# A four-layer kernel on one core: fp8 rounding in smaller groups, ScalarE scaling ahead, x first in the DMA queue and zero matmuls around its transposes

## The chip, the core and the metric

The kernel runs on one core of one Trainium2 chip, as one program of hand-ordered instruction streams for five engines: TensorE (matmuls and transposes, into PSUM), VectorE, ScalarE, GpSimd and SyncE (which here only starts DMAs). The metric is the device time of one execution in microseconds, as the median of several runs. Engines meet through semaphores alone, and each engine runs its own list strictly in order, so an instruction that waits holds up everything behind it in its list.

## What is computed

x is 8 batches of 256 tokens of 128 features, float32. Four sublayers follow each other, each with a residual and a layer norm:

```python
x = layernorm(x + gla(x))        # gated linear attention, 8 heads, scan over tokens
x = layernorm(x + ffn_fp8(x))    # one 128x128 matmul, x and weight rounded to fp8 (e4m3)
x = layernorm(x + spike_attn(x)) # q,k,v through 4 spiking steps, then softmax attention, 16 heads
x = layernorm(x + moe(x))        # 2 shared and 16 routed experts, the top 2 by a softmax router

def quant_fp8(x):
    amax = max(abs(x))                       # over the whole tensor, all batches
    scale = min(448 / max(amax, 1e-12), 448)
    return clip(x * scale, -448, 448).astype(float8_e4m3fn), 1 / scale
```

The scale of the second sublayer needs the maximum over all 8 batches, so nothing of sublayers 2 to 4 can start before sublayer 1 is done for the last batch.

## The kernel before

The work is tiled by batch (256 tokens, two chunks of 128). Every engine's list has the same five stages. `begin` loads x in four DMAs of two batches (semaphores `x0_in`), turns it with TensorE (`x_transposes`, L263), copies it out with ScalarE (`take_xTa`, L781), multiplies it with the gate weights (`gate_inputs`, L272) and makes the decays of all batches; then batch 0 follows. `batch(b)`, seven times, is sublayer 1 for one batch, and closes batch b-1. `fill` closes batch 7 (`gate_sum`, L1350; `residual`, `normal`), takes the maximum (`maximum`, `scale_of`), and brings sublayers 2 and 3 into motion. `step(i)` for i = 2 to 7 is a software pipeline over batches: attention of batch i, the fp8 layer of batch i+2, the projection of batch i-1 and the experts of batch i-2 run in one step. `drain` finishes batches 6 and 7.

The fp8 rounding is `quantize` (L1233), five VectorE operations: scale and clip, pick the exponent bits out of the 32-bit word, turn them into a large power of two, add it, subtract it again. `quant(n, b0, b1)` runs it over one batch, then three, then four, in `fill` between the other steps of the chain; its working tiles lie in `gT`, a buffer of sublayer 1. TensorE turns the result (`quantised`, L461), ScalarE copies it (`take_q8T`), TensorE multiplies (`ffn`), VectorE adds bias and residual (`take_ffn`, `ffn_sum`), GpSimd makes the reciprocal root (`inverse_ffn`), VectorE normalises (`ffn_end`, L1444). Then TensorE turns it (`turn_x2`) and projects (`query_key`, L483; `value`), ScalarE reads it out (`take_qk`, L904), VectorE thresholds it (`over`, L1457, three times, and `spikes_qk`), ScalarE masks the keys (`masks`, L915), TensorE makes scores (`score`, L440), ScalarE exponentials (`exps`, L863), TensorE sums values (`values`, L455). VectorE turns the sums back (`turn`, `attend`, `turn_back`), TensorE projects (`project`, L496).

`idle(n)` issues n matmuls whose result nobody reads, at places where TensorE would wait. `Chain` puts a semaphore between dependent VectorE operations: `link` counts, `meet` waits. Bank 5 of PSUM is shared by `turn_x2`, `query_key`, `value`, `project` and the fp8 layer in the steps, which is why `project` waits for `qk_sb`, ScalarE's `take_qk`.

## Time and profile before

| what | value |
|---|---|
| median of 3 runs | 291.93 us (291.39 to 292.24) |
| profiled execution | 292.15 us, span 290.4 us |
| TensorE busy | 263.3 us, 91% of the span |
| VectorE busy | 216.1 us, 74% |
| ScalarE busy | 177.6 us, 61% |
| GpSimd busy | 110.6 us, 38% |
| mean granted TensorE clock | 0.988 |
| chain that ended last | TensorE 71%, VectorE 14%, issue 5%, ScalarE 4% |

The span runs from the first to the last instruction; the time of a run is a little longer. Busy shares are averages over all stages, so they don't tell which engine a stage waits for. PE stands for TensorE, PEld for its weight loads, DVE for VectorE, ACT for ScalarE, POOL for GpSimd and SP for SyncE; L12 is line 12 of the kernel.

### The profile page before, as it was taken

Reading aid. Unit: us, or ns where it says so; the run is one execution under the profiler, and the core shown is the slowest. Engines: PE = TensorE matmul, PEld = TensorE weight load, DVE = VectorE, ACT = ScalarE, POOL = GpSimd, SP = SyncE. Lnnn points to the kernel's source line nnn. Section 1 sums busy time; section 2 is a strip of 40 time slices with the busy share of each in tenths; the row PEclk is TensorE's granted clock in tenths of the full one; section 3 lists DMA queues with packets and bytes.
Section 4 is the critical chain, followed back from the end, with each engine's and each line's share of the span. In section 5 each row is a group of like instructions: output and inputs, shape, how many; then the busy total and the mean of one; then the engine's idle time right before and its main releaser. Section 6 shows DMA issues by size and latency. Waiting matters only on the chain.

```text
span 290.4 us, 6795 instructions
## 1 busy us (share of the span) xinstructions
PE 263.3 (91%) x2473; PEld 170.0 (59%) x2473; DVE 216.1 (74%) x678; ACT 177.6 (61%) x335; POOL 110.6 (38%) x185
## 2 busy tenths in 40 slices
PE   2998999999999998767698899999999999999992
PEld 1574766767666684323344457667676766657772
DVE  0576674856748466569976999999999999857984
ACT  3785556445464553002789987978799787964340
POOL 5006082552816432110312234455435455431543
PEclk9999999999999999999689999999999999999999
DMA  6920000000000000000000000000000000000001
GB/s 175 370 85 2 1 20 21 0 20 3 18 20 2 18 3 2 0 0 0 2 1 2 1 2 2 18 2 2 20 0 21 3 18 2 1 20 1 0 20 36
DMA packets 7056, 6.84 MB, mean 24 GB/s; under 512 B 832, under 2 KB 5824, under 8 KB 7024
## 3 DMA queue, kind: packets, MB, share of 16 engines
q1 hardware_dynamic: 7024, 6.42, 7.1%
q8 instruction: 20, 0.33, 0.5%
q14 instruction: 12, 0.10, 0.1%
HBM read 5.37 MB, written 1.05 MB: 22 GB/s over the span
## 4 chain that ended last, share of the span: by engine, by line
PE 71%; DVE 14%; issue 5%; ACT 4%; POOL 3%; DMA 2%; SPq 0%; POOLq 0%; DVEq 0%; ACTq 0%
PE bank L517 9%; PE bank L360 9%; PE bank L455 8%; PE bank L542 6%; PE pair L393 4%; PE pair L440 3%; PE bank L416 3%; PE bank L329 3%; PE pair L397 3%; PE bank L347 3%; PE bank L483 2%; PE bank L315 2%; ACT ee L863 2%; PE bank L496 2%; PE bank L424 2%
## 5 line engine op out<-in xcount | busy, mean ns | idle before, releaser
L863 ACT ACTIVATE ee<-pair 128x1024 f32<-128x1024 f32 x64 | 63.4, 1025 | 2.7 <-PE pair L440 2.6
L455 PE MATMUL bank<-ee,va 128*32 128x256 f32 x512 | 35.2, 393 | 0.0
L517 PE MATMUL bank<-x3T,wup 128*128 128x256 f32 x128 | 34.6, 400 | 0.0
L360 PE MATMUL bank<-xT,amat 128*128 128x256 f32 x128 | 31.7, 385 | 0.2 <-ACT amat L803 0.2
L517 PEld LDWEIGHTS bank<-x3T,wup 128*128 128x128 f32 x128 | 22.2, 189 | 8.7 <-issue 6.7
L360 PEld LDWEIGHTS bank<-xT,amat 128*128 128x128 f32 x128 | 23.5, 190 | 5.9 <-issue 3.4
L1094 POOL TENSOR_TENSOR toT<-lpT,cst 32x1024 bf16<-32x1024 bf16 x14 | 26.5, 1910 | 1.3 <-PE pair L381 0.5
L1399 DVE TENSOR_TENSOR pp<-pair,dd 128x512 f32<-128x512 f32 x24 | 16.3, 681 | 13.9 <-PE pair L393 10.5
L830 ACT ACTIVATE gT<-bank 128x512 f32<-128x512 f32 x32 | 19.1, 598 | 11.1 <-PE bank L360 10.9
L1081 POOL TENSOR_SCALAR rstd<-mv 128x2 f32<-128x2 f32 x8 | 1.8, 225 | 52.4 <-DVE mv L1382 52.4
L455 PEld LDWEIGHTS bank<-ee,va 128*32 128x32 f32 x512 | 13.5, 111 | 13.1 <-issue 5.8
L872 ACT ACTIVATE th<-bank 128x256 f32<-128x256 f32 x32 | 12.2, 383 | 9.1 <-PE bank L517 8.8
L1254 DVE SCALAR_TENSOR_TENSOR xa<-rs,mv,rstd 128x128 f32<-128x128 f32 x16 | 16.7, 1085 | 1.1 <-POOL rstd L1082 1.1
L440 PE MATMUL pair<-qn,km 32*128 32x256 bf16 x256 | 15.2, 281 | 2.7 <-ACT ee L863 1.9
L1462 DVE SCALAR_TENSOR_TENSOR n<-cur,n 128x512 bf16<-128x512 f32 (+1 forms) x32 | 17.5, 546 | 0.1
L1370 DVE TENSOR_TENSOR rs<-bank,xs 128x256 f32<-128x256 f32 x8 | 3.4, 424 | 18.2 <-PE bank L347 18.2
L1081 POOL TENSOR_SCALAR ars<-amv 128x2 f32<-128x2 f32 x8 | 2.2, 278 | 37.3 <-DVE amv L1431 37.3
L393 PE MATMUL pair<-gT,xT 128*128 128x512 f32 x32 | 16.3, 595 | 0.0
L915 ACT ACTIVATE km<-kn,cst 128x256 bf16<-128x256 bf16 x32 | 14.2, 504 | 2.5 <-DVE qn L1471 2.5
L1554 DVE SCALAR_TENSOR_TENSOR ha<-th,bank 128x256 f32<-128x256 f32 x32 | 13.1, 410 | 2.7 <-ACT th L872 2.7
L884 ACT ACTIVATE cB<-bank 128x512 f32<-128x512 f32 x16 | 9.6, 600 | 6.8 <-PE bank L530 6.8
L838 ACT ACTIVATE dd<-pair 128x512 f32<-128x512 f32 x24 | 13.5, 605 | 0.0
(230 smaller groups left out, 600.6 us busy)
## 6 DMA issues: line engine op xcount, KB each, us to landing
gT<-x_dram SPq DMA_DIRECT2D x4, 256.0 KB, 4.5
xs<-x_dram SPq DMA_DIRECT2D x8, 128.0 KB, 2.3
out_dram<-yo SPq DMA_DIRECT2D x7, 128.0 KB, 1.8
wup<-wup_dram SPq DMA_DIRECT2D x1, 640.0 KB, 6.3
wqT<-wqT_dram SPq DMA_DIRECT2D x1, 512.0 KB, 5.6
wkT<-wkT_dram SPq DMA_DIRECT2D x1, 512.0 KB, 6.4
wdn<-wdn_dram SPq DMA_DIRECT2D x1, 320.0 KB, 6.7
wqkvo<-wqkvo_dram SPq DMA_DIRECT2D x1, 256.0 KB, 5.7
```

The source lines that it names most:

```text
L360: ins = nc.tensor.matmul(bank[5 - r % 2][:, k * S:(k + 1) * S], amat[:, 2 * r + k, :], xT[:, b % 2, 0:S], start=True, stop=True)
L393: ins = nc.tensor.matmul(bank[n % 2][:, :], xT[:, par, first:first + P], gT[:, par, :, P * u + half_:P * u + P], start=True, stop=True)
L440: ins = nc.tensor.matmul(bank[q][:, c * S:(c + 1) * S], km[32 * q:32 * q + 32, i % 2, g, c * P:(c + 1) * P], qn[32 * q:32 * q + 32, i % 2, ...
L455: ins = nc.tensor.matmul(bank[4][32 * q:32 * q + 32, (g // 2) * S:(g // 2 + 1) * S], flat[:, first:first + 32], ee[:, g % 2, q, c, :], sta ...
L517: ins = nc.tensor.matmul(bank[bk][:, n * S:(n + 1) * S], wup[:, k, n, :], x3T[:, mm % 2, :], start=True, stop=True)
L542: return nc.tensor.matmul(bank[bk][:, c * P:(c + 1) * P], src[:, k, c * P:(c + 1) * P], wdn[:, k, :], start=(k == 0), stop=(k == NBLK - 1))
L830: nc.scalar.activation(gT[:, b % 2, 2 * r:2 * r + 2, :], bank[5 - r % 2][:, :].rearrange("p (h t) -> p h t", h=2), ACT.Copy).then_inc(g_sb, 1)
L863: nc.scalar.activation(ee[:, g % 2, 2 * half_:2 * half_ + 2].rearrange("p q c t -> p (q c t)"), pair[half_][:, :], ACT.Exp, scale=1.0 / (S ...
L1094: nc.gpsimd.tensor_tensor(toT[32:64, c], lpT[32:64, b * 2 + c, :].unsqueeze(1).to_broadcast([32, H, P]), head_of[32:64].unsqueeze(2).to_br ...
L1254: ins = V.scalar_tensor_tensor(to(c), r[:, c:c + 1, :], mvb[:, c, 0:1], rs_[:, 1, c:c + 1].unsqueeze(2).to_broadcast([P, 1, D]), ALU.subtr ...
L1399: V.tensor_tensor(pp[:, u], bank[n % 2][:, :].rearrange("p (h t) -> p h t", h=H), dd[:, u], ALU.mult).then_inc(p_sb, 1)
L1462: return V.scalar_tensor_tensor(to[:, lo:hi], cur[:, lo:hi], thr[n], before[:, lo:hi], ALU.is_gt, ALU.add)
```

## The change

1. DMA queue: behind the identity and the first x load go two new small loads (the gate weights' 8 columns straight into `wgp`, and the first 8 columns of `rows`), then the other three x loads; the rest of `cst`, `wvg` and what follows come later, the rest of `rows` behind `esel`.
2. TensorE's `begin`: 14 zero matmuls of 256 columns before the identity is awaited, 4 after each x load's transposes. VectorE runs `sums_frame` ahead of `constants`.
3. `scale_of` loses the lower and upper limits (a column of ones in `amax` bounds the maximum from below); `rounded` works without the clip, with the exponents picked as 16-bit words into bf16.
4. Rounding in six groups of 1, 1, 2, 1, 2, 1 batches. ScalarE scales all but the first (`scale_x`). Five groups are rounded in `fill`, the sixth in `step(4)`.
5. The lists of all engines are put in a new order in `fill`, in the steps and in `drain`; `n0` is a new float32 tile for the first threshold.

```diff
@@ sync
             for k in range(B // 2):
                 sp.dma_start(xg(k), ...).then_inc(x0_in[k], 16)
                 if k == 0:
-                    sp.dma_start(wvg[:], a["wvg"]).then_inc(wvg_in, 16)
-                elif k == 1:
-                    sp.dma_start(cst[:, P:], a["cst"][:, P:]).then_inc(cst2_in, 16)
-            sp.dma_start(rows[:], a["rows"]).then_inc(c_in, 16)
+                    sp.dma_start(wgp[:, 0:H], a["wvg"][:, H * DV:]).then_inc(wg_in, 16)
+                    sp.dma_start(rows[:, 0:H], a["rows"][:, 0:H]).then_inc(c_in, 16)
+            sp.dma_start(cst[:, P:], a["cst"][:, P:]).then_inc(cst2_in, 16)
+            sp.dma_start(wvg[:], a["wvg"]).then_inc(wvg_in, 16)
@@ tensor, begin
+                first_idle(14)
                 for k in range(B // 2):
                     x_transposes(k)
+                    more_idle(4)
@@ tensor, fill
                 idle(9)
                 score(0, 0)
+                idle(9)
+                score(0, 1)
                 pe.wait_ge(vv_sb, 1)
                 turn_x2(1)
-                score(0, 1)
                 values(0, 0)
+                query_key(1)
+                score(0, 2)
+                values(0, 1)
+                pe.wait_ge(q8_sb, 3)
                 pe.wait_ge(f_rd, 2)
                 quantised(2, 7)
-                query_key(1)
                 ffn(2, 7)
-                score(0, 2)
-                values(0, 1)
+                pe.wait_ge(f_rd, 3)
+                quantised(3, 7)
                 score(0, 3)
...
@@ tensor, step
                 values(i, 0)
+                score(i, 2)
...
                 project(cc)
                 turn_weights(mm, bank_b(mm))
-                score(i, 2)
                 up(mm, 2, bank_a(mm))
...
-                score(i, 3)
...
                 up(mm, 4, bank_b(mm))
+                score(i, 3)
                 if front:
                     pe.wait_ge(vv_sb, bb + 1)
+                    pe.wait_ge(q8_sb, (4, 5, 5, 6)[ff - 4])
                     quantised(ff, 5)
@@ scalar
+            def scale_x(n):
+                b0, b1 = quant_of(n)
+                act.wait_ge(scale_sb, 2)
+                act.wait_ge(qy_sb, n)
+                nc.scalar.activation(scaled_x(n), xa[:, b0 * C:b1 * C, :], ACT.Copy, scale=sx[:, 2:3]).then_inc(qy_sb, 1)
@@ scalar, fill
                 take_q8T(0, 7)
+                scale_x(1)
                 take_x2T(0)
+                scale_x(2)
                 take_qk(0)
                 take_q8T(1, 7)
+                scale_x(3)
                 masks(0, 0)
-                exps(0, 0, 0)
                 for g in range(1, QG):
                     masks(0, g)
+                exps(0, 0, 0)
...
+                take_q8T(3, 7)
+                scale_x(4)
                 exps(0, 3, 0)
...
@@ scalar, step
                 tanh(mm, 1, bank_b(mm))
+                exps(i, 1, 1)
                 if back:
                     take_qk(bb)
-                exps(i, 1, 1)
+                exps(i, 2, 0)
                 take_weights(mm, bank_b(mm))
-                exps(i, 2, 0)
...
+                if i == 4:
+                    scale_x(5)
@@ vector
-                ch(V.tensor_scalar(y, src, scale, FP8_MAX, ALU.mult, ALU.min))
-                ch(V.tensor_scalar(m.bitcast(U32), y.bitcast(U32), 0x7F800000, None, ALU.bitwise_and))
-                ch(V.tensor_scalar(m, m, 2.0 ** -6, 1.5 * 2.0 ** 20, ALU.max, ALU.mult))
-                ch(V.scalar_tensor_tensor(y, y, -FP8_MAX, m, ALU.max, ALU.add))
+                ch(V.tensor_scalar(e.bitcast(U16), y.bitcast(U16)[:, :, 1::2], 0x7F80, None, ALU.bitwise_and))
+                ch(V.tensor_scalar(m, e, 2.0 ** -6, 1.5 * 2.0 ** 20, ALU.max, ALU.mult))
+                ch(V.tensor_tensor(y, y, m, ALU.add))
                 return V.tensor_tensor(dst, y, m, ALU.subtract)
-                ch(V.tensor_scalar(s[:, 0:1], s[:, 1:2], 1e-12, None, ALU.max))
-                ch(V.reciprocal(s[:, 1:2], s[:, 0:1]))
-                ch(V.tensor_scalar(s[:, 2:3], s[:, 1:2], FP8_MAX, FP8_MAX, ALU.mult, ALU.min))
+                ch(V.reciprocal(s[:, 0:1], s[:, 1:2]))
+                V.tensor_scalar(s[:, 2:3], s[:, 0:1], FP8_MAX, None, ALU.mult).then_inc(scale_sb, 1)
+                dve.wait_ge(scale_sb, index)
@@ vector, fill
+                gate_sum(B - 1, 1)
                 gate_sum(B - 1, 0)
-                gate_sum(B - 1, 1)
...
-                quant(0, 0, 1)
+                quant(0)
...
                 ffn_end(0)
-                quant(1, 1, 4)
+                quant(1)
...
                 lif0.link(over(1, 0, 2))
+                lif0.meet()
+                lif0.link(over(2, 0, 2))
                 take_ffn(1, 7)
                 lif0.meet()
-                lif0.link(over(2, 0, 2))
+                spikes_qk(0)
                 sums1 = Chain(dve, k_a, 1, 2)
                 sums1.link(ffn_sum(1))
-                lif0.meet()
-                spikes_qk(0)
                 take_v(0)
...
                 ffn_end(1)
-                quant(2, 4, B)
+                quant(2)
+                quant(3)
...
+                quant(4)
+                ffn_end(2)
...
@@ vector, step
                     sums.link(ffn_sum(ff))
+                if i == 4:
+                    quant(5)
@@ vector, drain
                 gated(one, 4, 3)
+                hidden(one, 4, 3)
                 route_begin(two)
...
                 last.link(route_less())
-                hidden(one, 4, 3)
```

## Rows read from the trace of the kernel before

**Rows 1.** Window: start:end, length; PE, PEld, DVE, ACT, POOL busy; granted clock; DMA
```profile
189.00:250.00 61.00, 61.00 (x601) 41.04 (x604) 57.03 (x206) 50.62 (x93) 29.27 (x54) 1.00 0.03 8
```
**Rows 2.** Timeline of the prologue: start, length, engine, line, operation, tiles, [idle before <-releaser]
```profile
6.52 3.09 PE L263 MATMUL pair<-cst,gT 128*128 128x128 f32 x12 [1.44 <-DMA gT<-x_dram]
...
7.67 3.16 ACT L781 ACTIVATE xTa<-pair 128x512 f32<-128x512 f32 x3 [1.49 <-PE pair L263]
...
12.03 0.60 ACT L787 ACTIVATE zT<-bank 128x512 f32<-128x512 f32 x1 [1.20 <-PE bank L272]
```
**Rows 3.** Timeline, last batch, scale and first rounding (its first and last of five)
```profile
115.58 0.42 DVE L1355 TENSOR_TENSOR t<-bank,el 128x256 f32<-128x256 f32 x1 [0.77 <-PE bank L339]
...
122.74 0.15 DVE L1245 TENSOR_SCALAR sx<-sx 128x1 f32<-128x1 f32 x1
...
123.40 0.34 DVE L1237 TENSOR_SCALAR gT<-xa,sx 128x256 f32<-128x256 f32 x1
...
124.89 0.42 DVE L1241 TENSOR_TENSOR q<-gT 128x256 bf16<-128x256 f32 x1
```
**Rows 4.** Timeline, second rounding and the first thresholds
```profile
130.66 0.96 DVE L1238 TENSOR_SCALAR gT<-gT 128x768 uint32<-128x768 uint32 x1
...
131.66 0.56 DVE L1239 TENSOR_SCALAR gT<-gT 128x768 f32<-128x768 f32 x1
...
132.24 0.84 ACT L904 ACTIVATE cur<-bank,cols 128x256 f32<-128x256 f32 x2 [1.22 <-PE bank L483]
...
134.12 0.42 DVE L1461 TENSOR_SCALAR n<-cur 128x512 bf16<-128x512 f32 x1
```
**Rows 5.** Timeline of ScalarE: first mask of the fill, first exponentials of the steps
```profile
137.47 0.51 ACT L915 ACTIVATE km<-kn,cst 128x256 bf16<-128x256 bf16 x1 [2.50 <-DVE qn L1471]
...
163.94 1.94 ACT L863 ACTIVATE ee<-pair 128x1024 f32<-128x1024 f32 x2
```
**Rows 6.** Waits of ScalarE in 137 to 166: us in total, times, longest
```profile
ACT cur L904 <- PE bank L483: 1.9, 2, 1.4
ACT ee L863 <- PE pair L440: 1.2, 3, 0.5
```
**Rows 7.** Windows of one microsecond, first and last around the seven with a lower clock
```profile
139.00:140.00 1.00, 0.00 (x0) 0.00 (x0) 0.72 (x3) 1.00 (x3) 0.85 (x1) 1.00 0.00 0
...
146.00:147.00 1.00, 1.00 (x15) 0.33 (x14) 0.00 (x0) 0.69 (x2) 0.00 (x0) 0.50 0.00 0
```
**Rows 8.** Page: GB/s in 40 slices of 7.26 us; ScalarE's copies of 128x512
```profile
GB/s 175 370 85 2 1 20 21 0 20 3 18 20 2 18 3 2 0 0 0 2 1 2 1 2 2 18 2 2 20 0 21 3 18 2 1 20 1 0 20 36
...
L830 ACT ACTIVATE gT<-bank 128x512 f32<-128x512 f32 x32 | 19.1, 598 | 11.1 <-PE bank L360 10.9
```
**Rows 9.** Lines L263 and L278: duration ns min/median/max, first and last start, form
```profile
L263 PE MATMUL pair<-cst,gT x16: 421/421/477, 4.0 to 9.2; 128*128 128x128 f32 x16
...
L278 PE MATMUL bank<-cst,zT x4: 272/273/330, 12.7 to 13.1; 128*128 128x128 f32 x4
```
**Rows 10.** Chain that ended last: start, us, what (slow stretch, then at full clock)
```profile
142.26 1.86 PE bank L455 x16
...
144.46 1.81 PE bank L483 x4
...
155.12 1.00 PE bank L455 x16
156.12 1.06 PE bank L483 x4
...
208.77 1.92 PE bank L517 x8
```
**Rows 11.** Window of step 4, columns as in rows 1
```profile
197.90:214.99 17.09, 17.09 (x167) 11.44 (x167) 16.46 (x62) 14.38 (x27) 8.51 (x16) 1.00 0.03 10
```
**Rows 12.** Timeline of step 4: ScalarE's copies of queries and keys
```profile
202.89 0.84 ACT L904 ACTIVATE cur<-bank,cols 128x256 f32<-128x256 f32 x2 [0.48 <-PE bank L483]
```
**Rows 13.** Timeline of the drain: TensorE turns the last routing weights
```profile
278.08 0.27 PE L524 MATMUL bank<-identb,comb 128*48 128x128 bf16 x2 [0.42 <-POOL comb L1129]
```

More of the change, by code:

```diff
@@ L257, in _, with first_idle, more_idle @@
         def _(pe):
-            pe.wait_ge(cst_in, 16)
+            def first_idle(n):
+                pe.wait_ge(warm_sb, 1)
+                for _ in range(n):
+                    nc.tensor.matmul(bank[6][:, 0:2 * P], warm[:, 0:P], warm[:], start=True, stop=True)
+                pe.wait_ge(cst_in, 16)
+            def more_idle(n):
+                for _ in range(n):
+                    nc.tensor.matmul(bank[6][:, 0:2 * P], warm[:, 0:P], warm[:], start=True, stop=True)
             def x_transposes(k):
@@ L1794, in step @@
                 rest.link(means(cr, cbn))
-                if back:
-                    lif.meet()
-                    lif.link(over(2, 0, 2))
+                gated(mm, 2, bank_a(mm))
                 rest.meet()
@@ L1804, in step @@
                     spikes_qk(bb)
-                hidden(mm, 2, bank_a(mm))
-                if back:
                     take_v(bb)
-                    dve.wait_ge(vv_sb, bb + 1)
-                    lif.link(over(0, 2, 3))
                 project_b(cc)
@@ L1820, in step @@
                     take_ffn(ff, 5)
+                if back:
+                    lif.meet()
+                    lif.link(over(1, 2, 3))
+                if front:
                     sums = Chain(dve, k_a, ff, 2)
                     sums.link(ffn_sum(ff))
+                if i == 4:
+                    quant(5)
+                if front:
+                    sums.meet()
+                    sums.link(means(qy, abn))
                 if back:
@@ L1875, in drain @@
                 route.end()
-                attention_sum(two)
-                hidden(one, 0, 7)
+                gated(one, 0, 7)
                 rest = Chain(dve, k_c, two, 1)
@@ L1880, in drain @@
                 rest.link(means(cr, cbn))
+                hidden(one, 0, 7)
                 rest.meet()
```

196 lines of the change are left out of this document (103 added, 93 removed).

## The prediction

> **What bounds the kernel now.** I read the page first, then stage windows, the chain, and timelines of three places. The page shows TensorE busy 91% of 290.4 us, VectorE 74%, ScalarE 61%; averages, so the stages come next. In the windows [rows 1] TensorE fills all 61.00 us of 189 to 250 (the steps). So the steps are bound by TensorE, and reordering its matmuls there wins only what a switch between kinds costs; the slack is where the page's slices show TensorE below 9 tenths: in the prologue (0 to 13), in the fill between the first layer and the steps (115 to 163), and in the drain.
>
> In the prologue [rows 2] TensorE waits for the second x load, issued at 2.10 and used at 6.52; twelve transposes run to 9.61; three ScalarE copies, 3.16 us, run back to back from 7.67 to 10.83; the last gate matmul needs the last copy, and the gates leave PSUM at 12.03. So that stretch is: landing, four transposes, three copies, one gate matmul.
>
> In the fill the chain is one of latencies. VectorE alone runs from 122.7 to 125.3 (scale, first rounding [rows 3]), and from 130.0 to 134.2 it rounds three batches, while the currents that it should threshold, read out by ScalarE from 132.24 for 0.84, are there at 133.08 [rows 4]. The first threshold starts at 134.12, the last of that round ends at 137.44, and only then can ScalarE mask. From 137.47 ScalarE is nearly the bound: it reaches the steps' first exponentials at 163.94 [rows 5], and its waits in that stretch, beyond the 2.5 us ahead of the first mask, are 1.9 and 1.2 us and one of 0.3 [rows 6], 3.4 us in 26.5. One cause is the clock: it is granted 1.00 in 139 to 140, with TensorE idle for all of that microsecond, and from then on it falls to 0.50 (1.2 GHz) until 147 [rows 7]. TensorE had 0.66 us of work in the three microseconds before.
>
> **The change, part by part.** *Prologue.* Two loads of 32 bytes a partition go behind the first x load; the 132 KB and 135 KB ones move behind x. SP issues one load every 0.47 us, so the second x load is issued 0.47 later (one extra issue ahead of it), the last at the same place, cst's rest 1.4 and wvg 2.8 later, all loads behind them 0.5 to 0.9. The running sums and values that need the first two come after the gates, and the big ones behind have 188 KB less ahead of them. Ahead of the last x load 267 KB fewer stand, ahead of the second 132; at the 370 GB/s of the page's second slice [rows 8] that is 0.7 and 0.4 us. The transposes: their matmuls read 421 ns against 273 ns for the same form at 12.7 [rows 9], although the granted clock reads 1.00; the first four took 1.09 us, those at 12.7 took 0.66. Zero matmuls from about 1 us on should bring the faster pace, 0.4 us on the four that count. The sixteen added later stand beside ScalarE's copies and cost nothing while those are last; uncovered they cost 16 x 0.11 = 1.7 us (half of what one of the fill's idle matmuls, twice as wide, takes). Landing: between 0.47 later and 1.4 earlier (the gap from the first x's end of transposes to the second's landing); I take 0.6 earlier, between the two figures by bytes. Sum **-1.0**, from +0.1 to -1.8; behind it the head products, running sums and decay follow at TensorE's pace, so it is passed on.
>
> Here the Trainium skill speaks against the change: "DMA: Bandwidth & Descriptors", Specifications, says that transfers below 512 bytes miss line rate because the engine reads, modifies and writes. The two new loads are such transfers, 256 packets ahead of x. By it the x loads would gain nothing, and the sum would be some 1.0 us worse; no row here shows a small load alone, so it is a rival below.
>
> *Last batch and scale.* gate_sum(7,1) moves into a wait, 0.77 us long, that its engine has anyway [rows 3]: -0.33 of pitch, less the 0.1 that a dependent pair then waits: **-0.2** (0 to -0.33). One of four scale operations goes, pitch 0.19: **-0.2**. Rounding 256 columns was five operations, 0.34 + 0.29 + 0.29 + 0.43 + 0.42 [rows 3]. The mask of exponents now reads every second 16-bit word, 0.2 to 0.4 (its nearest row is its own 0.29 before), the max and multiply goes to bf16 (0.16 to 0.29), the rest stays: **-0.1** (+0.1 to -0.25). Together **-0.5**: the first normalised batch stands at 129.6 instead of 130.1.
>
> *Rounding in smaller groups.* quant(1) is one batch without its scaling, about 1.4 us, or 1.8 if GpSimd, busy from 130.18 for 1.03, slows it as it seems to have slowed the mask of exponents (0.96 us against 0.56 for the next operation of the same size [rows 4]). Either way it ends before the currents, at 132.6, and the thresholds start there instead of at 134.12. Then 0.46 + 0.69 + 0.68, take_ffn 0.48, 0.34 + 0.42 = 3.1 us: the masks start at 135.7, **1.75 earlier** than 137.44. ScalarE's scaling of groups 1 and 2 lies in waits of 4.5 and 1.2 us that it had ahead of take_x2T(0) and take_qk(0); group 3 (0.4) ahead of the masks, which wait for VectorE; group 4 (0.6, as any 128x512 copy [rows 8]) is on ScalarE's path. From 135.7 ScalarE has 23.1 us of old work and 0.6 new. Its waits: if the clock holds, values(0,0) 1.00 and query_key(1) 1.06 [rows 10] behind turn_x2(1) end at 142.1, ScalarE is free at 141.5; score, values and quantised(2) end at 143.65, it is free at 142.9. That is 1.3; for batch 2 and x3 I allow another 1.0. 135.7 + 23.7 + 2.3 = 161.7 against 163.94: **-2.2**, the 0.5 above included. Ends: if the waits stay 3.4, -1.1; if they shrink to 1.3, -3.2. The zero matmuls around the first scores stand where TensorE waits for masks. New waits: q8_sb >= 3 ahead of quantised(2) has score, values and ScalarE's exponentials queued behind it; quant(2) ends near 141.8, so it isn't the last. VectorE's rounding in the fill falls from 1.9 + 4.2 + 5.1 us to about 1.8 + 1.4 + 2.2 + 1.4 + 2.0, and no part of it then stands last by this account; the float32 n0 leaves the thresholds at their times (none of their operands shrinks).
>
> *quant(5) in step 4.* About 1.4 us more on VectorE, which is busy 16.46 of 17.09 us there, 0.63 idle [rows 11]. The rest, 0.8, delays ffn_end(6) and the next step's routing, for which TensorE waits. Cost 0 (spread over two steps) to 1.4; I take **+0.5**. ScalarE's scale_x(5) lies in idle time: 14.38 of 17.09 busy.
>
> *Order within the steps.* The same matmuls. Four 128x256 matmuls take 1.06 behind another kind, eight take 1.92 [rows 10], so an entry from another kind costs 0.2. The new order saves one such entry at up(2) and makes one at quantised: **0**, from -0.2 to +0.2 in each of five steps. take_qk moves behind an exponential: before, ScalarE waited 0.48 for query_key at that place and project stood behind take_qk [rows 12]; now the exponential fills that wait, take_qk ends 0.5 later (204.2 instead of 203.73), and score(i,2), 0.34, moves ahead of project; TensorE would wait 0.1.
>
> *Drain.* hidden(6,4) leaves the last routing chain (0.41 at 274.87), which ends in TensorE's 0.42 wait for the weights at 278.08 [rows 13]: **-0.3**, 0 to -0.6.
>
> Sum: -1.0 - 2.2 + 0.5 + 0 - 0.3 = **-3.0**. The profiled run took 292.15 us (span 290.40 and 1.75 around it); it becomes 289.15. The median shown is 291.93, 0.22 below the profiled run, so the forecast is **288.9**.
>
> **The rivals.** *The prologue gives nothing*: the small loads eat what the bytes save, and the zero matmuls only fill. For it: the second x load is awaited 4.4 us after its issue, the first 2.8, and nothing in the trace says that the 132 KB between them are the cause; the queues were nearly still from 4.5 to 5.0. 288.9 + 1.0 = 289.9, to 290.4 if the later issue shows in full. The Trainium skill's rule above ("DMA: Bandwidth & Descriptors", Specifications) speaks for this rival.
>
> *The clock falls all the same*: then the stretch from turn_x2(1) to quantised(2) takes 0.66 + 1.86 + 1.81 + 0.85 + 1.86 + 0.33 = 7.4 us as in the slow stretch (its first values and what stood around them [rows 10]) instead of 4.1, and ScalarE's queue stands behind it: +3.3, 292.2. Against it: nine idle matmuls before and nine after the first score, 2 us each, where there were 0.66 us of work in three.
>
> *The steps get shorter*: up(2) saves its entry and quantised pays none, 5 x 0.2: 287.9; with the good ends of the fill and the drain, 286.6.
>
> *Slower: the steps' queues.* If ScalarE comes to tanh(1) late, take_qk is late by the whole exponential, 0.94. Project waits for it in TensorE's order; score(i,2) covers 0.34, and 0.6 in each of five steps is 3.0. VectorE waits at the same release and loses the idle time that quant(5) needs, so that costs 1.4 instead of 0.5. -3.0 + 3.0 + 0.9 is +0.9 in all: 292.8, and 293.5 if the fill's ScalarE waits stay 3.4 too. It decides once ScalarE reaches that exponential over 0.3 us later than at 202.4; against it stands that it idles 2.7 us a step.
>
> **How the numbers follow.** Forecast 0.50, prologue void 0.16, shorter steps 0.12, clock falls 0.12, steps' queues 0.10. About 0.3% (0.9 us) is what a measurement of this kernel can tell from no change, so faster means below 291.05, slower above 292.8. Faster: 0.48 + 0.15 + 0.12 + 0.03 = 0.78. Same: 0.02 + 0.01 + 0.07 + 0.03 = 0.13. Slower: 0.02 + 0.07 = 0.09. The forecast's own range is 287.6 to 290.4. To leave out no more than 2 in 10, the range goes from 286.6 (shorter steps) to 291.5, which leaves the last two rivals out.
>
> **What would show it.** Gates out of PSUM at 11.0 instead of 12.03; transposes of x near 273 ns; the threshold at 132.6 less the prologue's gain; granted clock 1.00 throughout 135 to 150; ScalarE at its first step exponentials 2.2 us earlier relative to the end of the batches; steps of 17.1 us, one of them 0.5 longer. I am wrong if the second x load isn't earlier, if the clock reads 0.50 anywhere behind the first scores, or if TensorE shows waits for ScalarE or VectorE in the steps.

## The result, and the profile after

The changed kernel takes 289.88 us (median of six runs, 289.50 to 290.49) where the kernel before takes 292.14 beside it: a ratio of 0.9916, 95% interval 0.9899 to 0.9934. It is faster by more than 0.3%, by 2.3 us where 3.0 were forecast, and inside the range. Measured again beside the experiments (e12 below) it took 289.63, ratio 0.9918. The sum was nearly right; several of its terms were not, and two of them missed by more than they were worth.

The profiled run took 290.12 us (span 288.3). Of the page, the busy times of the engines and the granted clock in 40 slices:

```profile
PE 266.9 (93%) x2510; PEld 171.3 (59%) x2512; DVE 217.8 (76%) x688; ACT 178.7 (62%) x340; POOL 109.4 (38%) x185
...
PEclk9999999999999999999999999999999999999999
```

Before, these were 91, 74 and 61% for TensorE, VectorE and ScalarE. Next the prologue, as in [rows 2] (timeline: start, length, engine, line, operation, tiles, idle time before it):

```profile
6.77 0.66 PE L288 MATMUL pair<-cst,gT 128*128 128x128 f32 x4 [1.70 <-DMA gT<-x_dram]
...
7.46 2.99 ACT L811 ACTIVATE xTa<-pair 128x512 f32<-128x512 f32 x3 [1.71 <-PE pair L288]
...
11.65 0.60 ACT L817 ACTIVATE zT<-bank 128x512 f32<-128x512 f32 x1 [1.20 <-PE bank L298]
```

The second x load is used 0.25 later than before (6.77 against 6.52), the four transposes behind it take 0.66 instead of 1.1, and the gates leave PSUM 0.38 earlier. Then the fill, as in [rows 3] to [rows 5]: the maximum that starts the scale and its second step, the first rounding, the first threshold, the first mask and the steps' first exponentials.

```profile
121.32 0.16 DVE L1448 TENSOR_REDUCE sx<-amax 128x1 f32<-128x9 f32 x1
121.90 0.29 DVE L1450 TENSOR_REDUCE sx<-pair 128x1 f32<-128x128 f32 x1 [0.41 <-PE pair L322]
...
122.69 0.34 DVE L1468 TENSOR_SCALAR gT<-xa,sx 128x256 f32<-128x256 f32 x1
...
132.32 0.43 DVE L1510 TENSOR_SCALAR n<-cur 128x512 f32<-128x512 f32 x1 [1.20 <-ACT cur L940]
...
135.30 1.70 ACT L951 ACTIVATE km<-kn,cst 128x256 bf16<-128x256 bf16 x4 [1.66 <-DVE qn L1520]
...
160.70 1.91 ACT L899 ACTIVATE ee<-pair 128x1024 f32<-128x1024 f32 x2
```

The threshold now waits for the currents, 1.20 us, where before the currents waited for VectorE. The clock: two of the windows of [rows 7], and ScalarE's waits in its stretch from the first mask to those exponentials, as in [rows 6]:

```profile
139.00:140.00 1.00, 1.00 (x14) 0.49 (x14) 0.93 (x3) 1.00 (x3) 0.69 (x1) 1.00 0.00 0
...
146.00:147.00 1.00, 1.00 (x15) 0.71 (x19) 0.90 (x5) 1.00 (x2) 0.00 (x0) 1.00 0.00 0
```
```profile
ACT km L951 <- DVE qn L1520: 1.7, 1, 1.7
ACT cur L940 <- PE bank L509: 1.1, 2, 0.8
ACT q8T L927 <- PE bank L490: 0.7, 1, 0.7
```

The granted clock stays at 1.00 (2.4 GHz), and beyond the wait ahead of the first mask ScalarE waits 1.8 us instead of 3.4. Then the steps. Step 4 answers to [rows 11]; the window behind it is step 5 (columns as in [rows 1]):

```profile
194.07:211.37 17.30, 17.26 (x166) 11.31 (x166) 16.54 (x59) 14.47 (x27) 8.08 (x15) 1.00 0.03 9
211.37:229.28 17.91, 17.54 (x166) 11.25 (x167) 17.15 (x66) 14.22 (x26) 8.86 (x17) 1.00 0.03 10
```

Both are longer than the 17.09 of before. With the start of each step's router as its mark, and the start of the maximum of 121.32 as the end of the batches, the two profiled runs divide like this. The third column is the kernel before with the clock held (e6 below), the fourth the changed kernel again (e12).

| stretch, us | before | changed | before, clock held | changed again |
|---|---|---|---|---|
| start to gates out of PSUM | 12.03 | 11.65 | 12.44 | 10.63 |
| to the scale's maximum | 109.81 | 109.67 | 109.81 | 109.82 |
| to the first threshold | 12.28 | 11.00 | 12.27 | 11.00 |
| to the first mask | 3.35 | 2.98 | 3.35 | 2.98 |
| to the first router | 25.06 | 23.60 | 22.87 | 24.01 |
| six steps | 101.90 | 102.93 | 101.89 | 102.91 |
| drain, from the last step's router | 25.94 | 26.51 | 25.94 | 26.49 |
| span | 290.4 | 288.3 | 288.6 | 287.8 |

So the change won 0.4 in the prologue, 0.1 in the batches and 3.1 in the fill, and lost 1.0 in the steps and 0.6 in the drain.

### The profile page after: what moved, and what is told of

It reads as the page before. It is cut to its first block, busy times and chain, and to the rows that moved or that the text cites. A ratio compares the mean times of both kernels' runs of the same rounds, so it can differ in the third digit from the quotient of the medians.

```text
span 288.3 us, 6896 instructions
## 1 busy us (share of the span) xinstructions
PE 266.9 (93%) x2510; PEld 171.3 (59%) x2512; DVE 217.8 (76%) x688; ACT 178.7 (62%) x340; POOL 109.4 (38%) x185
## 4 chain that ended last, share of the span: by engine, by line
PE 67%; DVE 14%; ACT 7%; issue 5%; POOL 3%; DMA 1%; SPq 1%; POOLq 0%; DVEq 0%; ACTq 0%
PE bank L543 9%; PE bank L386 9%; PE bank L481 7%; PE bank L568 5%; PE pair L419 4%; PE bank L442 3%; PE pair L466 3%; PE bank L355 3%; PE pair L423 3%; ACT ee L899 3%; PE bank L373 3%; PE bank L341 2%; PE bank L509 2%; PE bank L522 2%; PE bank L450 2%
## 5 line engine op out<-in xcount | busy, mean ns | idle before, releaser
L899 ACT ACTIVATE ee<-pair 128x1024 f32<-128x1024 f32 x64 | 64.1, 1024 | 6.7 <-PE pair L466 6.4
L481 PE MATMUL bank<-ee,va 128*32 128x256 f32 x512 | 34.3, 385 | 0.0
L466 PE MATMUL pair<-qn,km 32*128 32x256 bf16 x256 | 15.8, 273 | 2.2 <-ACT ee L899 1.4
L456 PE MATMUL bank<-lpT,identb 128*128 128x512 bf16 x56 | 13.1, 379 | 0.1
```

The lines of the kernel that those rows point to most:

```text
L466: ins = nc.tensor.matmul(bank[q][:, c * S:(c + 1) * S], km[32 * q:32 * q + 32, i % 2, g, c * P:(c + 1) * P], qn[32 * q:32 * q + 32, i % 2, ...
L481: ins = nc.tensor.matmul(bank[4][32 * q:32 * q + 32, (g // 2) * S:(g // 2 + 1) * S], flat[:, first:first + 32], ee[:, g % 2, q, c, :], sta ...
L899: nc.scalar.activation(ee[:, g % 2, 2 * half_:2 * half_ + 2].rearrange("p q c t -> p (q c t)"), pair[half_][:, :], ACT.Exp, scale=1.0 / (S ...
```

## The experiments

Each kernel is the changed one with the edit shown, unless it says otherwise. Where the time of a whole run scatters by more than the edit is worth, the stretch that the edit touches decides.

**e1: x3 ahead of the last exponential.** In the steps of the changed kernel TensorE shows no wait but one of 0.18 in step 5, yet those that have everything in them are 0.2 longer. The timelines of TensorE at the end of step 4, kernel before, and of TensorE and ScalarE there, changed kernel:

```profile
213.65 1.06 PE L542 MATMUL bank<-wdn,hc 128*128 128x128 f32 x8
214.54 0.52 PE L509 MATMUL bank<-wr,x3T 128*128 128x16 f32 x4
```
```profile
210.28 1.06 PE L568 MATMUL bank<-wdn,hc 128*128 128x128 f32 x8
211.37 0.62 PE L535 MATMUL bank<-wr,x3T 128*128 128x16 f32 x4
...
210.03 1.02 ACT L899 ACTIVATE ee<-pair 128x1024 f32<-128x1024 f32 x1
210.93 0.39 ACT L945 ACTIVATE x3T<-bank 128x256 f32<-128x256 f32 x1
```

The router needs x3T, which is copied from 210.93 to 211.32; the change had put that copy behind an exponential. From the start of the last eight down matmuls to the router it takes 1.09 instead of 0.89. The ends of matmuls are modelled, so the 0.2 between them read as busy time.

```diff
-                exps(i, 3, 1)
                 take_x3T(cc)
+                exps(i, 3, 1)
```

> The changed kernel with one edit in each of its six steps: ScalarE copies the transposed x3 out of PSUM ahead of the last exponential, not behind it. In the trace of the changed kernel the router starts 1.09 us behind the start of the second half's last eight down matmuls (210.28 to 211.37), and ScalarE's copy ends at 211.32; before it was 0.89. Theory: TensorE waits there for ScalarE, 0.2 to 0.3 in each of the three steps that have everything in them, less in the last two: steps of 17.0 to 17.1 instead of 17.3, in all 0.6 to 1.2 us less than the changed kernel, 288.7 to 289.3. Rival: the 0.2 are the price of the new order of kinds of matmul (up behind spread, score behind up), which this edit doesn't touch: 289.9, steps of 17.3, the router still 1.09 behind.

Measured: 288.76, ratio 0.9882 (0.9857 to 0.9908); steps of 17.70, 17.00, 16.99, 17.90, 16.69 and 15.59 where the changed kernel has 17.88, 17.29, 17.30, 17.91, 16.86 and 15.69. The same place:

```profile
209.32 1.06 PE L568 MATMUL bank<-wdn,hc 128*128 128x128 f32 x8
210.22 0.52 PE L535 MATMUL bank<-wr,x3T 128*128 128x16 f32 x4
...
209.30 0.38 ACT L945 ACTIVATE x3T<-bank 128x256 f32<-128x256 f32 x1
209.58 1.02 ACT L899 ACTIVATE ee<-pair 128x1024 f32<-128x1024 f32 x1
```

The router now starts 0.90 behind the down matmuls, and the steps lose 1.06 us in all. The theory holds; free of that wait the steps are 0.1 shorter than before, so the new order of matmuls costs nothing.

**e2: the last batch's rounding in the fill.**

```diff
-            return ((0, 1), (1, 2), (2, 4), (4, 5), (5, 7), (7, 8))[n]
+            return ((0, 1), (1, 2), (7, 8), (2, 4), (4, 5), (5, 7))[n]
...
                 quant(1)
+                quant(2)
                 lif0 = Chain(dve, k_lif, 0, 6)
...
-                if i == 4:
-                    quant(5)
```

> The changed kernel with the last batch's rounding moved from step 4 into the fill, behind that of batch 1, where VectorE idles 1.20 us ahead of the first threshold (130.69 + 0.42 to 132.32); its scaling on ScalarE goes there too. Theory: the 17.91 us of the step behind step 4 (the others with everything in them have 17.30) is that rounding, which makes VectorE late for the normalised batch and the routing: 0.6 comes back there, and the fill loses 0.2, since 1.40 of rounding stand in 1.20: 0.4 less than the changed kernel, 289.5. Rival: VectorE is too full in every step, and the late step is so without this rounding (GpSimd beside it slows VectorE): the step stays at 17.9 and the fill's 0.2 are lost on top, 290.1.

Measured: 289.12, ratio 0.9911 (0.9880 to 0.9942). Step 5 takes 17.29 instead of 17.91, as the steps ahead of it; the first threshold comes 0.10 later (11.10 behind the maximum). The theory holds: that rounding cost 0.6. How it did is seen at the start of step 5 of the changed kernel (timelines of VectorE, ScalarE and TensorE):

```profile
210.02 0.28 DVE L1280 TENSOR_SCALAR gT<-gT 128x256 uint16<-128x256 uint16 x1
...
211.06 0.42 DVE L1283 TENSOR_TENSOR q<-gT 128x256 bf16<-128x256 f32 x1
...
213.72 0.61 DVE L1297 SCALAR_TENSOR_TENSOR arA<-qy,amv,ars 128x128 f32<-128x128 f32 x2 [0.23 <-POOL ars L1124]
...
217.69 0.87 ACT L940 ACTIVATE cur<-bank,cols 128x256 f32<-128x256 f32 x2
...
218.67 0.68 PE L522 MATMUL bank<-wqkvo,aT 128*128 128x128 f32 x4 [0.18 <-ACT cur L940]
```

Four operations stand between 210.02 and 211.48; the normalised batch is there at 214.33, its transposes start at 214.48, and project, which stands behind the copy of queries and keys, waits for ScalarE. From start to start, 0.28 of the 0.61 by which step 5 is longer than step 4 comes at those transposes and 0.33 at project and the matmuls right behind it; of all this only the 0.18 reads as a wait.

**e3: GpSimd's order in the drain.** In the changed kernel an operation on two numbers a partition takes 0.64 us in the last routing (timelines of VectorE, GpSimd and TensorE, the last router first):

```profile
273.61 0.64 DVE L1590 SCALAR_TENSOR_TENSOR ls<-ls 128x2 f32<-128x2 f32 x1
...
273.51 0.73 POOL L1160 TENSOR_TENSOR hc<-hb,cB 128x256 f32<-128x256 f32 x1 [0.30 <-ACT cB L920]
...
271.16 0.62 PE L535 MATMUL bank<-wr,x3T 128*128 128x16 f32 x4 [0.32 <-ACT x3T L945]
...
276.03 0.27 PE L550 MATMUL bank<-identb,comb 128*48 128x128 bf16 x2 [0.70 <-POOL comb L1171]
```

```diff
-                weigh(one, 3)
                 parts_of_weights(two)
+                weigh(one, 3)
```

> The changed kernel with one edit in the drain: GpSimd splits the last batch's weights ahead of the other batch's third product, as in the kernel before, not behind it. In the changed kernel's trace an operation of VectorE on two numbers per partition takes 0.64 us (0.16 elsewhere) in the last routing and ends as that product of GpSimd ends. Theory: VectorE's small operation stands still while GpSimd runs, so it returns to 0.16 and the weights come 0.45 earlier; TensorE, which waits 0.70 for them, gains 0.3 to 0.45: 289.5. Rival: it is an accident of that one run, or the product now comes late for the last matmuls of batch 6: 289.9 or more.

Measured: 288.93, ratio 0.9904 (0.9878 to 0.9929); from the last router to the end 16.69 instead of 17.18. The same operation, the last router and TensorE's wait:

```profile
272.83 0.16 DVE L1590 SCALAR_TENSOR_TENSOR ls<-ls 128x2 f32<-128x2 f32 x1
...
270.38 0.62 PE L535 MATMUL bank<-wr,x3T 128*128 128x16 f32 x4 [0.32 <-ACT x3T L945]
...
274.77 0.27 PE L550 MATMUL bank<-identb,comb 128*48 128x128 bf16 x2 [0.22 <-POOL comb L1171]
```

It is back at 0.16, TensorE waits 0.22 instead of 0.70, and 0.48 is won between the last router and the turn of its weights (4.39 instead of 4.87; the kernel before has 4.58, from 273.50 to 278.08 of [rows 13], so it is 0.2 less than there). The theory holds: VectorE stood still until GpSimd's product ended at 274.24. It is no accident of one run either: the operation takes 0.64 or 0.65 in all nine profiles that have the changed kernel's drain, and 0.16 in the three with this edit (e3, e4, e10).

**e4: VectorE's order in the drain as well.**

```diff
                 rest.link(means(cr, cbn))
-                hidden(one, 0, 7)
                 rest.meet()
                 variances(cmv, cbn).then_inc(cmv_sb, 1)
                 rest.end()
+                hidden(one, 0, 7)
...
-                attention_sum(two)
                 route.meet()
                 route_weights(one)
                 route.end()
+                attention_sum(two)
```

> As the run before it, and in VectorE's order in the drain the mean and the variance of the last attention's sum stand together again, with the first hidden block behind them, and the weights of batch 6 ahead of the attention sum. Theory: these two operations between the sum and the normalised batch cost 0.3, and the late weights 0.2: with the other edit the drain, from the last step's router to the end of the span 26.5 us in the changed kernel and 26.0 before, comes to 25.7 to 25.8, 0.7 less: 289.2. Rival: the drain is bound by what stands behind (ten down matmuls and the layer norm), and only the 0.3 of the run before comes: 289.5.

Measured: 288.99, ratio 0.9918 (0.9890 to 0.9946); the drain takes 25.87 instead of 26.51 (before the change 25.94): 0.64, where 0.7 had been expected. Up to the last router it takes 9.20 instead of 9.33 (before the change 9.07), so VectorE's order is worth 0.13, less than the 0.5 that it was thought to cost; the other 0.13 stays open.

**e5: without the zero matmuls behind the first score.**

```diff
                 score(0, 0)
-                idle(9)
                 score(0, 1)
```

> The changed kernel without the nine zero matmuls behind the first score; those ahead of it stay, as before the change. The first profile of the changed kernel read a granted clock of 1.00 all through the fill; four profiles of its variants read 0.50 for some 4 us in the middle of it (144 to 149) and reached the steps 0.4 later relative to the end of the batches. Theory of the prediction: without them the clock falls as early and as long as before the change (0.50 from 140 to 147), and the fill loses up to 3.3: 292 to 293. Rival, from those four profiles: TensorE isn't the bound there, a fall costs some 0.4 whether early or late, so the time stays within 0.5 of the changed kernel's 289.9.

Measured: 291.86, ratio 0.9967 (0.9939 to 0.9995), 2.0 above the changed kernel's first median and 2.2 above its second. The stretch from the first mask to the first router takes 26.81 instead of 23.60. One-microsecond windows of it:

```profile
136.00:137.00 1.00, 0.04 (x4) 0.00 (x0) 0.97 (x6) 1.00 (x3) 0.38 (x2) 1.00 0.00 0
138.00:139.00 1.00, 0.72 (x8) 0.14 (x4) 0.96 (x4) 1.00 (x2) 0.38 (x1) 0.50 0.00 0
...
142.00:143.00 1.00, 1.00 (x3) 0.82 (x3) 0.43 (x1) 0.00 (x0) 0.00 (x0) 0.50 0.00 0
...
149.00:150.00 1.00, 1.00 (x8) 0.66 (x11) 0.25 (x2) 1.00 (x2) 0.00 (x0) 0.50 0.00 0
```

TensorE had 0.04 us of work in the microsecond from 136, and the clock then stood at 0.50 (1.2 GHz); in 142 to 143 TensorE is full at that clock while ScalarE has nothing to do. Of its twelve runs six had a mean clock of 0.982 and took 292.0 to 294.0, two had 0.988 (291.5 and 291.7), one 0.994 (290.8), and three had 0.998 or 0.999 and took 289.5 to 289.9: without the zero matmuls the clock falls in most runs, not in all. By the ratio all the other edits together are worth 1.0 us. The theory holds and the rival falls. But the profiled run has two low stretches, an early one from 137.94 to 144.77 and another from 148.18 to 151.60, and its 3.2 pays for both. The late, short fall that the rival's text speaks of is the second kind. By itself it costs 0.4 (e12), which leaves 2.8 for the early one, where 3.3 had been worked out.

**e6: the kernel before, with the nine zero matmuls.** To the kernel before:

```diff
                 score(0, 0)
+                idle(9)
                 pe.wait_ge(vv_sb, 1)
```

> The kernel before with nine zero matmuls behind the first score and nothing else. Theory of the prediction: the low clock was a cause of ScalarE's waits, so holding it gives 1 to 2 us of the fill: 290 to 291. Rival: what bound the fill of the kernel before is VectorE's rounding ahead of the thresholds, which the clock doesn't touch; the clock may rise earlier, and the time stays within 0.5 of 292.

Measured: 290.32, ratio 0.9940 (0.9922 to 0.9957). One line gives 1.8 of the change's 2.3 us (by the ratio, and by the spans of the profiled runs, 290.4 and 288.6). The microsecond from 140, where the clock began to fall before ([rows 7]), and ScalarE's waits behind its first mask:

```profile
140.00:141.00 1.00, 0.89 (x5) 0.20 (x2) 0.75 (x4) 1.00 (x4) 0.24 (x1) 1.00 0.00 0
```
```profile
ACT ee L864 <- PE pair L440: 0.8, 2, 0.5
ACT cur L905 <- PE bank L483: 0.7, 2, 0.5
```

The thresholds stay where they were (12.27), and the stretch behind the first mask falls from 25.06 to 22.87, below the changed kernel's 23.60. ScalarE goes from its first mask to the steps' exponentials in 24.29, the changed kernel, also at full clock, in 25.40; the windows of these stretches, first here and then in the changed kernel, have it busy for 22.85 and 23.45:

```profile
137.87:162.16 24.29, 20.57 (x243) 10.24 (x247) 21.80 (x61) 22.85 (x38) 6.01 (x10) 1.00 0.01 2
```
```profile
135.30:160.70 25.40, 21.57 (x249) 10.27 (x247) 23.27 (x68) 23.45 (x39) 6.19 (x10) 1.00 0.00 1
```

So the clock is worth 2.2 in the profiled runs (25.06 to 22.87), and all else that the change does to the fill 0.9: 1.64 won ahead of the first mask, 0.7 given back behind it (ScalarE has 0.6 more to do and waits 0.5 longer up to its exponentials; 0.4 of that is made up by the first router).

**e7: the small loads behind x.**

```diff
-                if k == 0:
-                    sp.dma_start(wgp[:, 0:H], a["wvg"][:, H * DV:]).then_inc(wg_in, 16)
-                    sp.dma_start(rows[:, 0:H], a["rows"][:, 0:H]).then_inc(c_in, 16)
+            sp.dma_start(wgp[:, 0:H], a["wvg"][:, H * DV:]).then_inc(wg_in, 16)
+            sp.dma_start(rows[:, 0:H], a["rows"][:, 0:H]).then_inc(c_in, 16)
```

> The changed kernel with the two loads of 32 bytes a partition behind all four x loads, not behind the first. In five profiles with the changed order TensorE used the second x load at 5.39, 5.60, 5.72, 6.77 and 7.09 (issued at 2.57), at 6.52 in the one of before (issued at 2.10). Theory that the small loads hold x up: it is issued at 1.64 and used ahead of 5.0, and the gates' copy out of PSUM, 10.4 to 12.0 in those five, comes at 10.0 or earlier; 0.5 to 1.0 less than the changed kernel. Rival: the queues decide by themselves when the second load lands, between 5.4 and 7.1 whatever stands ahead of it, and the time scatters by that 1.5 as before: no difference in the median.

Measured: 289.68, ratio 0.9924 (0.9905 to 0.9943). The second x load, issued 0.9 earlier, is used at the usual time, and its transposes run at the slower pace (the timeline of TensorE, with the four zero matmuls ahead of them):

```profile
4.89 1.06 PE L282 MATMUL bank<-warm 128*128 128x256 bf16 x4
5.75 1.06 PE L287 MATMUL pair<-cst,gT 128*128 128x128 f32 x4
```

Yet TensorE doesn't wait for the load there: it comes straight from its zero matmuls, and the load has been there since 4.95, earlier than in any of the eleven profiles with the small loads ahead (5.19 to 7.05, median 5.70). The pages of this run and of e12, median of the four x loads from issue to landing:

```profile
gT<-x_dram SPq DMA_DIRECT2D x4, 256.0 KB, 3.5
...
gT<-x_dram SPq DMA_DIRECT2D x4, 256.0 KB, 3.2
```

So the time doesn't change, as the rival had it, but not for its reason. From issue to landing the transfers take no longer with the small loads ahead; what these cost is two places in SyncE's list, 0.94. The 0.75 by which the load lands earlier is lost on TensorE, which stands in zero matmuls at the slower pace until 5.75. One profile shows this, and a run with fewer zero matmuls there was not made.

**e8: no zero matmuls in the prologue.**

```diff
-                first_idle(14)
+                first_idle(0)
...
-                    more_idle(4)
+                    more_idle(0)
```

> The changed kernel without any of its zero matmuls in the prologue (none ahead of the first x load, none between the transposes). Theory: the four transposes that count then take 1.09 us instead of 0.61 to 0.66, as in the kernel before, and the gates leave PSUM 0.4 later for the same landing of the second x load: 4.88 behind the first use of that load in the changed kernel (6.77 to 11.65), 5.3 here, and some 0.4 on the time. Rival: the transposes' pace is not theirs to set (in four of six profiles with them the first four transposes took 1.06 to 1.09 all the same), and nothing changes: 4.9, and the time as the changed kernel's.

Measured: 290.01, ratio 0.9931 (0.9909 to 0.9952), 0.4 above the changed kernel beside it (e12). From the second load's use at 5.75 to the gates at 11.03 it takes 5.28; with the zero matmuls 4.89. The theory holds, with a reason that its text didn't have. The traces have no record of the granted clock ahead of its first rise, and the windows print 1.00 for time without a record. The first record, at 1.00, begins at 7.68 here and, in the two profiles of the kernel before (e6 is the other), at 10.55 and 11.98; these three have no zero matmuls in the prologue. In the eleven profiles that have them it begins between 3.84 and 6.83 (4.92 in e12). Throughout, four transposes that end ahead of that instant take 1.06 to 1.12, and four that start behind it 0.60 to 0.66. So the zero matmuls bring the rise forward, and not always far enough: in e7 it comes at 6.83, and the same stretch takes 5.31 with all of them.

The profile also shows what stands next when the gates are early:

```profile
13.41 2.05 PE L310 MATMUL bank<-wkT,wqT 128*128 128x128 f32 x16 [1.07 <-DMA wkT<-wkT_dram]
```

The products of the heads wait 1.07 for wkT, one of the loads that the change put later.

**e9: the groups of before, 1, 3 and 4 batches.**

```diff
-            return ((0, 1), (1, 2), (2, 4), (4, 5), (5, 7), (7, 8))[n]
+            return ((0, 1), (1, 4), (4, 8))[n]
```

(and the calls and counts that go with it)

> The changed kernel with the rounding in the groups of the kernel before (1, 3 and 4 batches, none in step 4); ScalarE still scales the second group, and the third at the place of the changed kernel's third. Theory: the small groups are what the fill won. Three batches take VectorE 3.0 to 3.4 us where one takes 1.9, so the first threshold, 11.0 behind the start of the scale's reduction in the changed kernel, comes 0.4 to 0.8 later, and batch 2's transposes wait for four batches more of rounding (4.1 instead of 2.8 ahead of the second thresholds): the steps begin 1 to 2 us later, step 5 is 0.6 shorter, in all +0.4 to +1.4. Rival: four operations instead of five, the scaling off VectorE and the new orders are what counted, and the groups are free: the steps begin within 0.3 of the changed kernel, and with the shorter step the time is 0.3 to 0.6 less.

Measured: 288.59, ratio 0.9880 (0.9859 to 0.9900), 1.0 below the changed kernel's second measurement; the stretches account for 0.4 of that, and the rest stays open. The first threshold comes 0.17 later, the first router 0.2 later than in the runs with the same clock, and step 5 takes 17.29. The rival holds: the small groups are worth 0.2 in the fill, and the last of them, put into step 4, costs 0.6 there.

**e11: as e9, all scaling on VectorE.**

```diff
-                if n == 0:
-                    V.tensor_scalar(y, xa[:, b0 * C:b1 * C, :], sx[:, 2:3], None, ALU.mult).then_inc(qy_sb, 1)
+                V.tensor_scalar(y, xa[:, b0 * C:b1 * C, :], sx[:, 2:3], None, ALU.mult).then_inc(qy_sb, 1)
```

(and no scaling on ScalarE)

> The run with the groups 1, 3 and 4 once more, but with all scaling on VectorE: what is left of the change's rounding are four operations for five, two of them on half as many bytes. Theory: ScalarE's scaling is what the fill won. VectorE's 768 columns take 1.0 us more ahead of the first threshold and its 1024 columns 1.3 more ahead of the second: the steps begin 1.0 to 1.5 later than with ScalarE's scaling (38.17 behind the start of the scale's reduction there): 289.6 to 290.1 where that run had 288.6. Rival: the orders of the fill are what it won, ScalarE is the bound and has 1.5 less to do without the scaling: the first threshold comes 0.8 later, the steps within 0.3 of the same place: 288.6 to 288.9.

Measured: 289.73, ratio 0.9929 (0.9902 to 0.9955). The first threshold comes 0.65 later than in e9 (11.82 behind the maximum), the first router 0.54 later (38.71 against 38.17); the rest of the 1.1 includes 0.42 in which TensorE waits for wkT in the prologue. In between the two: ScalarE's scaling is worth 0.5, half of the theory.

**e10: all mended.** The edits of e1, e2 and e4 together, and these zero matmuls:

```diff
                 values(0, 1)
+                idle(2)
...
                 quantised(2, 7)
+                idle(2)
                 ffn(2, 7)
+                idle(2)
```

> The changed kernel with the edits of the first four runs together (x3 ahead of the last exponential, the last batch's rounding in the fill, the drain's two orders), and six zero matmuls more in waits of TensorE around the rounding of batch 2, so that the low clock found in 144 to 149 doesn't come. Theory: the terms add: 1.1 (x3, measured in the steps) + 0.3 (the same in step 5, now free of the rounding) + 0.6 (step 5) + 0.6 (drain) and 0.4 where the clock had fallen, less 0.1: 2.5 to 2.9 less than the changed kernel, 287.0 to 287.4 from its median of 289.9, and steps of 17.0. Rival: they share a cover, VectorE being nearly full in the steps, so that one stop's end shows the next: 288 to 288.5.

Measured: 287.16 (286.94 to 287.36), ratio 0.9836 (0.9802 to 0.9870): faster than both kernels. Steps of 17.76, 17.00, 16.99, 16.99, 16.70 and 15.58, 1.9 less than the changed kernel; drain 25.87, 0.6 less. In the fill the clock stays at 1.00, but the stretch from the first mask to the first router takes 24.02, as with the late fall in e12 (24.01): these six zero matmuls cost what they save. The theory holds but for them.

**e12: the changed kernel again.**

> The changed kernel itself, beside these three. Theory: its profiled run had a late second x load (used at 6.77, 5.4 to 7.1 in six profiles with the same prologue), so the median here is below that of its first measurement: 289.3 to 289.6 with the gates out of PSUM at 10.4 to 11.2. Rival: the two medians differ by chip and not by that load: 289.9, gates at 11.6.

Measured: 289.63, ratio 0.9918 (0.9887 to 0.9949). The second x load is used at 5.74 and the gates are out at 10.63, so the prologue is that of the theory. But the clock fell for 3.4 us (144.87 to 148.28), which the first profile hadn't shown, and the stretch from the first mask to the first router is 0.4 longer:

```profile
146.00:147.00 1.00, 1.00 (x10) 0.42 (x13) 0.64 (x4) 1.00 (x3) 0.00 (x0) 0.50 0.00 0
```

Of the profiles with the changed kernel's zero matmuls in the fill, two are without that fall, and the stretch takes 23.60 and 23.59 there (the first one and e7); in the eight with it, e12 among them, it takes 23.92 to 24.31.

## Why the prediction was right, and where it wasn't

**What bounds.** TensorE in the steps, latencies and ScalarE in the fill: right. That TensorE shows no idle time was taken to mean that reordering could only move the cost of switches; e1 shows a wait of 0.2 a step that no idle column shows.

**Prologue, -1.0.** The first profile has -0.38, since the second load came 0.25 later instead of 0.6 earlier. That was the load's scatter: in the eleven profiles with this order of loads it lands between 5.19 and 5.77 eight times and between 6.48 and 7.05 three times, median 5.70; with the order before it landed at 6.47 and, in e6, at 6.05. So 0.6 was a fair middle, and -1.40 stands in e12. The 0.4 of the transposes is the right size (e8: 0.39) with a misread reason: the prediction took them to be slow at a granted 1.00, where the trace has no record of the clock yet (e8). The rival that the prologue gives nothing falls with the -1.40. The rule of the Trainium skill that transfers below 512 bytes miss line rate ("DMA: Bandwidth & Descriptors", Specifications) doesn't show in the x loads behind such transfers: the second takes 3.1 us from issue to landing with the small loads ahead (median) and 3.3 without (e7). What was missed is that the gain isn't always passed on: wkT, put later, holds TensorE 1.07 in e8 and 0.42 in e11, and zero matmuls at the slower pace hold it 0.8 in e7.

**Last batch, scale, first rounding, -0.5.** From the gates to the scale's maximum -0.14, from there to the first normalised batch -0.27 (7.65 to 7.38): 0.4. Right.

**First threshold and masks.** Forecast 132.6 and 135.7 less the prologue's gain; measured 132.32 and 135.30, and with the 0.38 added 132.70 and 135.68. The times are right, and the reason is half right: one batch ahead of the thresholds instead of three is worth 0.17 (e9), the scaling moved to ScalarE 0.65 (e11 against e9), and the remaining 0.46 of 1.28 lies with the fewer and smaller operations and the orders, which no run separates.

**ScalarE's stretch behind the masks, -0.5 (0.6 of work, -1.1 of waits).** It came to -1.07. Two mis-sized terms lie under it, and that one offsets half of the other is luck: the clock alone is worth 2.2 (26.47 to 24.29 in e6), where a part of 1.1 was given to it, and the new orders and the scaling cost 1.1 (24.29 to 25.40), where 0.6 was counted. The rival "the clock falls all the same" was priced at 3.3; in e5 it measures 3.2 together with a late fall, and 2.8 by itself. What was not foreseen is that late fall, worth 0.4, which the changed kernel shows in some of its runs.

**quant(5), +0.5.** 0.62 (e2). The size is right and half of the path: 0.28 of it comes with the late normalised batch, as named, and the rest at project, behind ScalarE's copy, and not at the routing.

**Order within the steps, 0.** This is the step that failed: +1.03 in six steps with quant(5), 0.4 of it without. The matmuls' order does what was said (17.0 in e1). But the change also put ScalarE's copy of x3 behind the last exponential, and the prediction, which followed the copy of queries and keys through ScalarE's queue, never followed this one. Its rival of the steps' queues named the right engine and the wrong copy: project waits for the copy of queries and keys in step 5 alone, 0.18. With the copy of x3 put back, the steps are 1.06 shorter (e1).

**Drain, -0.3.** It came to +0.6, the second step that failed. Taking hidden(6,4) out of the chain was costed alone, and that term is right: with GpSimd's order mended (e3) it takes 4.39 from the last router to the turn of its weights, 0.2 less than before. But the change also moved a spread copy on ScalarE ahead of two tanh, which let GpSimd's product start while VectorE routed, and set GpSimd's split of the weights behind it: +0.48 (e3). VectorE's new order ahead of it costs 0.13 (e4), and another 0.13 ahead of the last router stays open. Every moved line of the drain had to be costed, not the one that looked like the aim.

**Its signs of being wrong.** All three showed somewhere: the second load wasn't earlier in the first profile (6.77 against 6.52), the clock reads 0.50 behind the first scores in e12, and TensorE waits for ScalarE in the steps (0.18 in step 5 by the profile, and the 0.2 of e1). One sum is off as well: in the rival of the steps' queues 292.8 and 1.1 more make 293.9, not 293.5. Nothing else was worked out from it.

Together: the steps and the drain came out 1.4 worse than forecast, the fill up to the first router 1.0 better, and the prologue in the profiled run 0.6 worse; the sum fell short by 0.7 to 1.0 for that reason and not because one term was off. That it came so near is in part luck, since the fill's surplus paid for most of the steps and the drain.

## What to carry to other kernels

When a change has many edits, list every instruction that changes its place on every engine, and for each the one that waits for it; the edits that cost here (a copy behind an exponential, a product ahead of a split) had no part in what the change was about. A full TensorE row doesn't rule out waits: compare start to start, from one kind of matmul to the next, between the two kernels. Try the smallest part alone: nine zero matmuls in the kernel before gave 1.8 of 2.3 us. And zero matmuls stand in the list like any others: where the clock hasn't risen yet, they can hold up work whose data is there (0.8 us in e7).

## What the runs showed of the hardware

- A VectorE operation on two numbers a partition took 0.64 instead of 0.16, and ended at 274.25 as GpSimd's product ended at 274.24 (e3 took this away). The Trainium skill ("Trainium Architecture — The Big Picture", What this means for kernel authors) says that the two engines share a pair of ports under an exclusive lock; the trace agrees for this pair of operations. Even a tiny VectorE operation can so wait for the end of GpSimd's. It isn't so beside every GpSimd operation: in four of the changed kernel's steps the same operation ran in the middle of a TENSOR_SCALAR of 0.8 us on GpSimd (128x128) and took 0.21.
- In fourteen profiles the record of TensorE's granted clock begins with a rise, between 3.84 and 11.98, and the windows print 1.00 for the time ahead of it. The float32 transposes there show another pace: 1.06 to 1.12 for four that end ahead of that instant, 0.60 to 0.66 for four that start behind it. A 1.00 ahead of the first record tells nothing of a matmul's pace.
- One and the same kernel showed the clock at 1.00 through the whole fill in one profile and at 0.50 from 144.87 to 148.28 in another (e12), 0.4 us apart.
